# Message-passing kernel on one core: sum of z and relu rows no longer stored, woven stage reordered, histogram comparisons split

### Which function is being tuned?

```python
x = x + _L0_gnn_ref(layernorm_relu(x), edge_index, W0)             # x1
x = x + _L1_gnn_ref(layernorm_relu(x), W, q, k, bias, src, dst)     # z = x1 + relu bias, plus edge terms
x = x + _L2_gnn_ref(h := layernorm_relu(x), ...)                    # edge terms only, later
# layer 3, for every one of 50,000 rows of 128:
h      = relu(layernorm(x))                                         # the relu rows, hh
x_norm = layernorm(h) * ln_g + ln_b
x_cat  = elu(concat([gat(x_norm, W1, ...), gat(x_norm, W2, ...)]))
return x + (h + x_cat @ Wu + bu)                                    # z + hh + x_cat @ Wu + bu
```

### Which lines change?

In the prelude the comparison that makes the short block of side 1 moves from VectorE to GpSimd, and the loops over tiles are written out. In the woven stage the sum of z and relu rows and its store are gone; ScalarE normalises the first half of each pair (`n0`), with a factor `nr` that VectorE makes, VectorE only the second half, now behind the x1 rows and their statistics; ScalarE's parts stand in another order. In the output stage the x1 rows (`tab`) and the relu rows are loaded in place of the sum, GpSimd adds them, and VectorE adds the sum of both biases, one turn later than it added one.

```diff
+        def _(pool):
+            wait_alone(g, pool, s_parts, 1)
+            for t in range(T):
+                if t >= PER:
+                    wait_alone(g, pool, s_mm, 2 * (t - PER) + 2)
+                pool.tensor_scalar(hi1[:, t % PER, 1, :], g.iota_lo[:, 0:P], part[:, 0, 1, t:t + 1], None, ALU.is_equal).then_inc(s_hi, 1)
...
-            v.sem_inc(s_cmp, 2 * PER)
-            with v.Fori(0, T // PER) as i:
-                for k in range(PER):
-                    for side in range(2):
-                        v.wait_ge(s_mm, i * 2 * PER + 2 * k + side + 1)
-                        v.tensor_scalar(hi1[:, k, side, :], g.iota_lo[:, 0:P], part[:, 0, side, bass.ds(i * PER + k, 1)], None, ALU.is_equal)
-                        v.tensor_scalar(lo1[:, k, side, :], g.iota_lo[:, :], part[:, 1, side, bass.ds(i * PER + k, 1)], None,
-                                        ALU.is_equal).then_inc(s_cmp, 1)
+            v.sem_inc(s_parts, 1)
+            for t in range(T):
+                k = t % PER
+                for side in range(2):
+                    if t >= PER:
+                        v.wait_ge(s_mm, 2 * (t - PER) + side + 1)
+                    if side == 0:
+                        v.tensor_scalar(hi1[:, k, side, :], g.iota_lo[:, 0:P], part[:, 0, side, t:t + 1], None, ALU.is_equal)
+                    v.tensor_scalar(lo1[:, k, side, :], g.iota_lo[:, :], part[:, 1, side, t:t + 1], None, ALU.is_equal).then_inc(s_cmp, 1)
...
+            for t in range(T):
+                k = t % PER
+                for side in range(2):
+                    if side == 1:
+                        pe.wait_ge(s_hi, t + 1)
+                    pe.wait_ge(s_cmp, 2 * t + side + 1)
...
-                    for table, rows, done, stored in ((g.hr, hh, nd.hh, w_h), (g.zh_s, zh, nd.zz, w_o), (g.nr, n_, nd.nn, w_n)):
-                        wait_alone(g, sp, done, p.now())
+                    wait_alone(g, sp, nd.n0, p.one())
+                    for table, rows, done, stored in ((g.hr, hh, nd.hh, w_h), (g.nr, n_, nd.nn, w_n)):
+                        wait_alone(g, sp, done, p.now() if done is nd.hh else p.one())
...
-                p = pair(2)
-                if p:
-                    s = p.slot(2)
-                    if p.k >= 2:
-                        wait_alone(g, pool, w_o[s], 16 * p.uses(2))
-                    for m in MEMBERS:
-                        wait_alone(g, pool, nd.hh, p.now(m))
-                        pool.tensor_tensor(zh[s][:, of(m), :], z[s][:, of(m), :], hh[s][:, of(m), :], ALU.add).then_inc(nd.zz, 1)
...
-                        v.wait_ge(nd.zz, n1.back(2, m))
+                        v.wait_ge(nd.hh, n1.back(2, m))
...
-                if n2:
-                    s = n2.slot(2)
-                    v.wait_ge(nd.rh, n2.one())
-                    if n2.k >= 2:
-                        v.wait_ge(w_n[s], 16 * n2.uses(2))
-                    for m in MEMBERS:
-                        normalise(v, hh[s][:, of(m), :], mvh[:, of(m), :], rh[:, of(m)], n_[s][:, of(m), :], nd.nn)
...
                     stats(v, c, g, x1[s], sx, mx, ed.sx)
+                if n2:
+                    s = n2.slot(2)
+                    v.wait_ge(nd.rh, n2.one())
+                    if n2.k >= 2:
+                        v.wait_ge(w_n[s], 16 * n2.uses(2))
+                    v.wait_ge(nd.n0, n2.one_back(1))
+                    v.scalar_tensor_tensor(nr[:, :], mvh[:, of(0), 0], -1.0, rh[:, of(0)], ALU.mult, ALU.mult).then_inc(nd.nr, 1)
+                    normalise(v, hh[s][:, of(1), :], mvh[:, of(1), :], rh[:, of(1)], n_[s][:, of(1), :], nd.nn)
...
+                    a.wait_ge(nd.nn, n2.one_back(2))
+                    a.wait_ge(nd.n0, n2.one_back(2))
                     for m in MEMBERS:
-                        a.wait_ge(nd.zz, n2.back(2, m))
-                        a.wait_ge(nd.nn, n2.back(2, m))
...
-                if e3:
-                    a.wait_ge(ed.tx, e3.now())
-                    a.wait_ge(ed.pq, e3.back(1))
-                    a.activation(hTx[:, :], pX[:, :], ACT.Relu).then_inc(ed.hx, 1)
-                if e3:
-                    a.wait_ge(ed.pq, e3.now())
-                    if e3.k >= 2:
-                        a.wait_ge(w_q[e3.slot(2)], 16 * e3.uses(2))
-                    a.activation(pq[e3.slot(2)][:, :], pX[0:R_, :], ACT.Copy).then_inc(ed.pe, 1)
-                if n2:
-                    a.wait_ge(nd.sh, n2.one())
-                    a.wait_ge(nd.nn, n2.back(1))
-                    rstd(a, g, c, mvh, rh, nd.rh)
...
                     a.activation(et[:, :, :], et[:, :, :], ACT.Exp, scale=-1.0, bias=g.log2_col[:, :]).then_inc(ed.r2, 1)
+                if e3:
+                    a.wait_ge(ed.tx, e3.now())
+                    a.wait_ge(ed.pq, e3.back(1))
+                    a.activation(hTx[:, :], pX[:, :], ACT.Relu).then_inc(ed.hx, 1)
+                if n1:
+                    a.wait_ge(nd.sz, n1.one())
+                    a.wait_ge(nd.hh, n1.back(1))
+                    rstd(a, g, c, mvz, rz, nd.rz)
+                if n2:
+                    a.wait_ge(nd.sh, n2.one())
+                    a.wait_ge(nd.nn, n2.one_back(1))
+                    a.wait_ge(nd.n0, n2.one_back(1))
+                    rstd(a, g, c, mvh, rh, nd.rh)
...
-                if n1:
-                    a.wait_ge(nd.sz, n1.one())
-                    a.wait_ge(nd.hh, n1.back(1))
-                    rstd(a, g, c, mvz, rz, nd.rz)
+                if e3:
+                    a.wait_ge(ed.pq, e3.now())
+                    if e3.k >= 2:
+                        a.wait_ge(w_q[e3.slot(2)], 16 * e3.uses(2))
+                    a.activation(pq[e3.slot(2)][:, :], pX[0:R_, :], ACT.Copy).then_inc(ed.pe, 1)
+                if n2:
+                    s = n2.slot(2)
+                    a.wait_ge(nd.nr, n2.one())
+                    if n2.k >= 2:
+                        a.wait_ge(w_n[s], 16 * n2.uses(2))
+                    for j in range(J):
+                        last = a.activation(n_[s][:, j, :], hh[s][:, j, :], ACT.Identity, scale=rh[:, j:j + 1], bias=nr[:, j:j + 1])
+                    last.then_inc(nd.n0, 1)
...
-                    sp.dma_start(base[s][:, :, :], p.rows(g.zh_s)).then_inc(l_b[s], 16)
+                    sp.dma_start(base[s][:, :, :], p.rows(g.tab)).then_inc(l_b[s], 16)
+                    wait_alone(g, sp, nd.zh, p.one_back(2))
+                    sp.dma_start(hh[p.slot(2)][:, :, :], p.rows(g.hr)).then_inc(l_h[p.slot(2)], 16)
...
-                b = edges(0)
+                b, p = edges(0), pair(1)
                 if b:
                     wait_alone(g, pool, ed.ts, b.back(4))
                     gather(pool, g.nr, g.row_x[:, b.tiles()], rows[b.slot(4)], l_s[b.slot(4)])
+                if p:
+                    rows_ = base[p.slot(4)]
+                    wait_alone(g, pool, l_b[p.slot(4)], 16 * p.uses(4) + 16)
+                    wait_alone(g, pool, l_h[p.slot(2)], 16 * p.uses(2) + 16)
+                    pool.tensor_tensor(rows_[:, :, :], rows_[:, :, :], hh[p.slot(2)][:, :, :], ALU.add).then_inc(nd.zh, 1)
...
+            v.tensor_tensor(biases[:, :], g.b1_rows[:, :], g.bu_rows[:, :], ALU.add).then_inc(s_0, 1)
...
-                    s = n1.slot(4)
-                    v.wait_ge(l_b[s], 16 * n1.uses(4) + 16)
-                    v.tensor_tensor(base[s][:, :, :], base[s][:, :, :], g.bu_rows[:, :].unsqueeze(1).broadcast_to([P, 2 * J, P]), ALU.add).then_inc(nd.bb, 1)
                 if n2:
+                    s = n2.slot(4)
+                    v.wait_ge(nd.zh, n2.one())
+                    v.tensor_tensor(base[s][:, :, :], base[s][:, :, :], biases[:, :].unsqueeze(1).broadcast_to([P, 2 * J, P]), ALU.add).then_inc(nd.bb, 1)
```

More of the change, by code:

```diff
@@ L396, in prelude @@
         g.sem("nn_" + n) for n in ("zh", "cmp", "mm", "all", "vec", "deg", "norm", "sum", "pre", "row", "out", "turned"))
+    s_parts, s_hi = g.sem("nn_parts"), g.sem("nn_hi")
     PER = 8
@@ L478, in _ @@
             a.activation(cols[:, 0, :], cols[:, 0, :], ACT.Exp, scale=-0.5).then_inc(s_norm, 1)
+        @block.gpsimd
+        def _(pool):
[4 more added lines that the diff above has]
+                pool.tensor_scalar(hi1[:, t % PER, 1, :], g.iota_lo[:, 0:P], part[:, 0, 1, t:t + 1], None, ALU.is_equal).then_inc(s_hi, 1)
         @block.vector
@@ L534, in _ @@
                 pe.matmul(ph[:, side, :], zh[:, 0:P], zh[:, :], start=True, stop=False)
[L535 to L540, removed]
+            for t in range(T):
[4 more added lines that the diff above has]
+                    pe.wait_ge(s_cmp, 2 * t + side + 1)
+                    pe.matmul(ph[:, side, :], hi1[:, k, side, :], lo1[:, k, side, :], start=False, stop=False).then_inc(s_mm, 1)
             for side in range(2):
@@ L1023, in layer0_edges @@
     ed = events(g, "e0_", "cp ti sc yy ss ssw ri q r2 x1 sx rx yx tx hx pq pe".split())
-    nd = events(g, "nb_", "z sz rz nm hh zz sh rh nn".split())
+    nd = events(g, "nb_", "z sz rz nm hh sh rh nr n0 nn".split())
```

(38 more changed lines are left out.)

### What did one profiled run look like?

The page is one execution under the profiler, slowest core; times in us unless marked ns, Lnnn a source line. Parts: engine busy times, 40 slices in busy tenths (PEclk is TensorE's granted clock), DMA queues, the critical chain, the costliest instruction groups (busy, mean ns, idle before and its releaser), DMA issues. The chain is left out here.

```text
span 4406.1 us, 66823 instructions
## 1 busy us (share of the span) xinstructions
PE 2981.6 (68%) x12342; PEld 1689.0 (38%) x12342; DVE 3436.7 (78%) x10172; ACT 2152.9 (49%) x5600; POOL 2066.3 (47%) x1915
## 2 busy tenths in 40 slices
PE   5966644333344999567999322888887999707886
PEld 1255533222232444223444111544444666503443
DVE  6989968888886888675555686799995666698997
ACT  0058866666663222153212265677774666404554
POOL 0045567777774654005554000555555555204776
PEclk9967767777666999778999655899998999858999
DMA  2079966666663222174322297344444656503332
GB/s 51 2 223 309 310 212 225 212 210 213 212 225 101 68 63 59 24 213 118 64 62 57 79 246 203 101 131 123 128 126 149 201 192 198 163 0 114 114 113 87
DMA packets 621057, 628.07 MB, mean 143 GB/s; under 512 B 167332, under 2 KB 494590, under 8 KB 614468
## 3 DMA queue, kind: packets, MB, share of 16 engines
q1 hardware_dynamic: 572900, 523.78, 39.6%
q0 software_dynamic: 48000, 102.76, 9.5%
HBM read 333.97 MB, written 296.91 MB: 143 GB/s over the span
## 5 line engine op out<-in xcount | busy, mean ns | idle before, releaser
L1417 PE MATMUL r_pM<-r_masked,wr 128*128 128x512 f32 x1600 | 750.3, 622 | 55.3 <-DVE r_masked L1368 55.2
L1368 DVE SCALAR_TENSOR_TENSOR r_masked<-r_typ,r_hT 128x512 f32<-128x512 f32 x800 | 493.5, 687 | 239.9 <-ACT r_hT L1395 189.0
L1417 PEld LDWEIGHTS r_pM<-r_masked,wr 128*128 128x128 f32 x1600 | 308.8, 199 | 427.3 <-issue 298.5
L1259 PE MATMUL e_pY<-ident,e_agg 128*128 128x128 f32 x400 | 134.1, 439 | 406.8 <-DVE e_agg L1134 381.6
L741 POOL DMA_INDIRECT q_rows<-nr,row_x x200 | 258.0, 1290 | 194.8 <-PE q_pT L590 134.6
L2445 POOL DMA_INDIRECT out<-o_base,o_at_o x200 | 266.7, 1333 | 133.8 <-issue 66.3
L1259 PEld LDWEIGHTS e_pY<-ident,e_agg 128*128 128x128 f32 x400 | 107.0, 327 | 418.6 <-issue 234.5
L741 POOL DMA_INDIRECT r_xs<-tab,r_at_s x200 | 216.4, 1082 | 87.9 <-issue 46.3
L741 POOL DMA_INDIRECT r_xs<-h_tab,r_at_s x200 | 215.7, 1079 | 87.8 <-issue 47.0
L590 PE MATMUL g_pT<-ident,g_hT 128*128 128x128 f32 x400 | 95.2, 381 | 230.0 <-ACT g_hT L1799 177.1
L741 POOL DMA_INDIRECT i_hs<-hr,i_at_s x200 | 191.1, 956 | 88.0 <-issue 47.5
(11 more groups left out here) (416 smaller groups left out, 8943.0 us busy)
## 6 DMA issues: line engine op xcount, KB each, us to landing
xz<-na_xz SPq DMA_DIRECT2D x49, 1040.0 KB, 5.8
r_typ<-vec_s SPq DMA_DIRECT2D x100, 256.0 KB, 3.4
g_al<-alpha_s SPq DMA_DIRECT2D x100, 256.0 KB, 4.1
na_xz<-in_x SPq DMA_DIRECT2D x49, 512.0 KB, 7.0
tab<-na_x SPq DMA_DIRECT2D x49, 512.0 KB
e_xin<-tab SPq DMA_DIRECT2D x49, 512.0 KB
hr<-e_hh SPq DMA_DIRECT2D x49, 512.0 KB, 3.7
zh_s<-e_zh SPq DMA_DIRECT2D x49, 512.0 KB
```

Source lines behind the costliest of these rows:

```text
L1259: pe.matmul(pY[s][:, cols], agg[s][:, cols], g.ident[:, :], start=True, stop=False)
L1368: v.scalar_tensor_tensor(masked[:, r, :], typ[d.slot(4)][:, :], float(r), hT[d.slot(2)][:, :], ALU.is_equal, ALU.mult).then_inc(ev.mk, 1)
L1417: pe.matmul(pM[s][:, :], g.wr[:, layer * R_ + r, :], masked[:, r, :], start=(r == 0), stop=(r == R_ - 1)).then_inc(ev.mm, 1)
```

### How fast was the old version?

| what | before |
|---|---|
| time, median of 3 runs | 4407.27 us (4401.42 to 4411.29) |
| profiled execution, its own time | 4407.76 us |
| span of that execution | 4406.1 us |
| VectorE (DVE) busy | 3436.7 us, 78% |
| TensorE (PE) busy | 2981.6 us, 68% |
| ScalarE (ACT) busy | 2152.9 us, 49% |
| GpSimd (POOL) busy | 2066.3 us, 47% |
| sums of z and relu rows on GpSimd (L1105) | 98 operations, 161.7 us, 1667 ns each |
| stores of zh_s | 49 of 512 KB |

### Faster or slower?

The edit saved 2.2% of the run time.

The changed kernel takes 4304.93 us (median of 4 runs, 4301.48 to 4315.55), the kernel before 4404.35 us (4 runs, 4401.10 to 4411.29): ratio 0.9776, 95% interval 0.9755 to 0.9798, so 99 us less. The execution profiled after the change is the slowest of its four; its span of 4313.7 us is 92.4 us under that of the one profiled before.

What follows compares the result with a forecast made beforehand. VectorE was taken to bound the woven stage and pace the prelude's histogram, TensorE to bound the output stage. Gains add: 64 + 15 - 4 = 75 us off 4407, so 4332 us, range 4300 to 4370.

Steps and rivals of the forecast that it cites:

- 15 less in the prelude: Prelude histogram, paced by VectorE: 200 of its 400 short comparisons go to GpSimd, taking 15 us off, at most about 32.
- 4 more in the output stage: Output stage, bounded by TensorE: GpSimd's moved addition just fits and 25.6 MB more is read, charged at 4 us.
- the main term: Woven stage: 1.3 us less a turn, 64 us in 49 turns.
- one hidden wait of 0.61 us: Woven stage: tanh subtraction and its statistics between the deviation's request and use should hide VectorE's 0.61 us wait.
- ScalarE counted at 12.1 us of work a turn: Woven stage: about 10.5 us of own work plus 1.6 us for four more operations, close under VectorE's 12.5 us.
- The way named for a slower kernel: Output stage: GpSimd's addition slows VectorE and gathers, TensorE waits 83 us; ScalarE bounds woven stage; about 4420 us; slower 0.03.
- The condition: Prelude histogram: GpSimd must make one comparison in under about 0.68 us beside a busy VectorE.

### Why was the prediction right in the sum and wrong in its terms?

The forecast was 4332 us in a range of 4300 to 4370, from 64 us less in the woven stage, 15 less in the prelude and 4 more in the output stage. Measured are 4304.93 us, and 115.4 less, 11.7 less and 34.0 more in those stretches. The direction and the range held. The range held in part by luck: the main term came out 51 us larger than forecast, the output stage took back 30 us more than forecast, and the two misses pull in opposite directions. With the first alone the forecast's sum would have been 4281 us, below its range.

**Main cause: the woven stage's new order, with half of the normalising on ScalarE.** The clean turn, one in which neither the loop of four starts again nor GpSimd and VectorE collide, fell from 14.04 to 11.96 us. With all else changed but both engines in the old order, the kernel took 4423.92 us, 119 us more than the changed kernel, and the stage 730.6 us in place of 619.3. With only ScalarE's tanh part put back behind the reciprocal deviation of the relu rows, the kernel took 4461.13 us and the stage 767.5 us: VectorE then waited 3.1 us a turn for the tanh rows. With only VectorE's normalising put back to its early place the kernel took 4355.80 us, with VectorE normalising both halves in the new order 4351.65 us.

**The step that failed: VectorE was taken as the only bound of the woven stage, and the reorder was priced at one wait.** The forecast counted 1.07 us taken off VectorE, less 0.13 us for a small operation, and one hidden wait of 0.61 us. But a chain of equal length stood beside VectorE's work: statistics of the relu rows on VectorE, deviation and then the whole tanh part on ScalarE, x1 rows on VectorE. Its lines in the clean turn of the kernel before:

```profile
911.21 0.64 DVE L829 BATCH_NORM_AGGREGATE e_mvh<-e_sth 128x2 f32<-128x6 f32 x8 [0.16 <-DVE e_sth L825]
...
911.88 0.30 ACT L577 ACTIVATE e_rh<-e_mvh,eps_ln 128x8 f32<-128x8 f32 x1 [0.83 <-DVE e_mvh L829]
912.22 0.21 ACT L578 ACTIVATE e_rh<-e_rh 128x8 f32<-128x8 f32 x1
912.33 1.12 ACT L1227 ACTIVATE e_et<-e_pY,e_q 128x128 f32<-128x128 f32 x4
...
914.15 0.72 ACT L1230 ACTIVATE e_et<-e_et,log_col 128x512 f32<-128x512 f32 x1
```

From the end of the statistics (911.85) to the x1 rows (914.91) it is 3.06 us. VectorE's 2.14 us of normalising stood inside that gap, with 0.61 us of waiting before and 0.31 us behind it. With both engines in the old order, and the halving kept, the median turn stayed at 14.09 us (before: 14.13), and VectorE's wait for the tanh rows grew from 0.31 to 1.13 us instead. So the halving gained next to nothing there (the stage took 730.6 us, 734.7 before); in the new order it is worth 0.96 us a turn, about what was counted for it. Only the tanh part ahead of the deviation makes the saved time count.

**The term that was mis-sized: 1.3 us a turn, measured 115.4 / 49 = 2.36 us.** The forecast's own parts, 1.07 - 0.13 + 0.61, make 1.55 us; it took 1.3, with ScalarE counted at 12.1 us of work a turn, close under VectorE's 12.5. ScalarE has room: in the clean turn shown it waits 0.68 us for VectorE, so it works about 11.3 us. The 0.31 us ahead of the x1 rows, which the forecast did not count as gain, went too. That makes 1.86 us; the clean turns fell by 2.08 us. Turns outside the clean ones gained more. In the kernel before, GpSimd's sum of z and relu rows, which the change takes out of this stage, ran into some of VectorE's z operations, and turns of 15.1 us stood among those of 14.0. The z operations by tile, before and after (shortest, median and longest in ns), and VectorE and GpSimd in one such turn of the kernel before:

```profile
L1148 DVE TENSOR_TENSOR e_z<-e_xin,b_rows x98: 666/682/1754, 608.1 to 1330.5; 128x512 f32<-128x512 f32 x98
...
L1152 DVE TENSOR_TENSOR e_z<-e_xin,b_rows x98: 675/684/699, 596.3 to 1205.4; 128x512 f32<-128x512 f32 x98
...
890.66 2.35 DVE L1148 TENSOR_TENSOR e_z<-e_xin,b_rows 128x512 f32<-128x512 f32 x2
...
890.91 3.23 POOL L1105 TENSOR_TENSOR e_zh<-e_z,e_hh 128x512 f32<-128x512 f32 x2 [0.61 <-ACT e_hh L1208]
```

Nine of the 98 z operations took about 1.75 us, some 1.07 us each over the rest, 9.6 us in all. How much of the gain this is, no run shows: in the old order, with the sum gone and the halving kept, the stage took 730.6 us against 734.7 before.

**The output stage: 4 us forecast, 34 measured.** The forecast asked whether GpSimd has room for the addition, and it has. It did not price what the addition holds up. The way named for a slower kernel, that VectorE is slowed and TensorE waits, is what happened in this stage, at 34 us in place of the 83 us supposed. The timelines of the changed kernel, VectorE and GpSimd:

```profile
3495.16 0.69 DVE L2249 TENSOR_TENSOR q_base<-q_pU,q_base 128x512 f32<-128x512 f32 x1 [2.13 <-PE q_pU L2324]
3495.77 2.20 DVE L2243 SCALAR_TENSOR_TENSOR q_ro<-q_eo,q_ro 128x1024 f32<-128x1024 f32 x1
...
3494.54 2.35 POOL L2226 TENSOR_TENSOR q_base<-q_base,q_hh 128x1024 f32<-128x1024 f32 x1 [0.58 <-DMA q_hh<-hr]
```

The addition ends at 3496.89 and the elu operation at 3497.97, 1.08 us later, though it began at 3495.77 and takes 1.22 us alone: most of it ran only after the addition. In the whole trace, 48 of the 98 elu operations overlap an addition and take 2.31 us on average; the other 50 take 1.22 us. TensorE, which bounds the stage, waited 25.2 us for the elu rows. Without the addition (the relu rows then missing from the output), and with all loads, they took 1216 ns, the stage 462.7 us (462.2 before) and the kernel 4274.08 us. The Trainium skill, page "SBUF — State Buffer", section "SBUF: two separate sides", says that a VectorE operation with two SBUF inputs and a GpSimd operation that reads SBUF hold one shared pair of ports exclusively, the later one waiting for the whole instruction. This trace agrees that one waits for the other: `q_ro` has two SBUF inputs, and 47 of the 48 end 1.08 to 1.10 us after the addition, while beside the 48th, which kept its 1.22 us, the addition took 3.09 us. It does not show that the earlier start wins: two of the 47 began 0.3 and 0.6 us before the addition by the recorded times, which are rough for GpSimd.

**The moved sum as a whole brought nothing.** With GpSimd's sum and its store back in the woven stage and the output stage of before, the kernel took 4308.02 us: 25 us more in the woven stage, 34 us less in the output stage.

**The prelude: 15 us forecast, 11.7 measured.** The condition was a GpSimd comparison within about 680 ns; it takes 813 ns, so GpSimd paces the histogram now, and weight loads wait 96.3 us for it. No run isolated this part.

Still open: nearly every fourth turn of the woven stage, where the loop of four starts again, is 2 to 6 us longer than its neighbours in each kernel run here (17.9 to 18.4 us before, about 15.5 after), with VectorE idle ahead of `e_nn` for nothing that the profile shows. What sets its length was not tried; it makes up part of the gain beyond the clean turns.

### What carries over to other kernels?

An engine that looks full may be filling a gap that another engine's chain sets; before counting its saved time as gain, ask what ends the wait behind the saved work and whether that end moves too. The cheap part of such a change can be the order: put the long part whose inputs are ready early ahead of the short part that waits for the other engine. When work moves to an idle engine, price which of the busy engines' operations it blocks, not only whether it fits.

### What did the runs show of the hardware that was not expected?

One GpSimd addition of 128x1024 beside VectorE stretched single VectorE operations from 1.22 to as much as 4.07 us, while VectorE operations that read one of their two inputs from PSUM kept their time. Groups of the output stage, before and after:

```profile
L2222 DVE TENSOR_TENSOR q_base<-q_pU,q_base 128x512 f32<-128x512 f32 x89 | 61.5, 691 | 109.1 <-PE q_pU L2297 109.1
...
L2249 DVE TENSOR_TENSOR q_base<-q_pU,q_base 128x512 f32<-128x512 f32 x98 | 67.8, 692 | 118.8 <-PE q_pU L2324 117.0 <-issue 1.7
```

45 of the 98 after the change ran while an addition did, none of these for over 694 ns. The 25.6 MB of further loads in the output stage cost under 1 us (462.7 against 462.2 us).
